# Expert results weighted on leaving PSUM and scattered with an add onto the residual, the second bias as a matmul

## The chip, the cores and the metric

The kernel runs on one core of one Trainium2 chip. The metric is the device time of one execution in microseconds; lower is better.

## The reference, cut to what matters

A graph convolution and an attention mixer give a residual stream `x` of 2500 nodes by 256 features. The change lies in what follows, a mixture of 8 experts with two of them per node:

```python
xt = _layernorm(x)                                  # (2500, 256)
probs = softmax(xt @ Wr + br)                       # 8 experts
top_p, top_idx = top_k(probs, 2)
weights = top_p / top_p.sum(-1, keepdims=True)
xn = (xt - mean) * rsqrt(var + eps)
xe = xn[None] * ln_g[:, None] + ln_b[:, None]       # per expert
h = gelu(einsum('end,edh->enh', xe, W1) + b1)       # hidden size 1024
y = einsum('enh,ehd->end', h, W2) + b2
out = x + (weights * y[chosen two experts]).sum()   # per node
```

The kernel computes only the two chosen experts of each node.

## The kernel before, in words

Everything lies in one SBUF tensor `mem` (in the profile every tile of it is called `mem`) and one PSUM tensor `ps` of eight banks. Each engine has its own hand-written program, and semaphores order them. Products of fp32 numbers are made of three fp16 products (`three`, lines 1217 to 1221): each operand is split into a high half and a low half, so most TensorE rows carry the lines 1219 to 1221.

**Residual.** After the graph layers `acc` (20 tiles of 128 nodes by 256) holds the residual `x` in SBUF. A normalised copy goes to `xn2` and, by five SyncE stores (line 384), to the DRAM table `xrows`.

**Router.** VectorE finds the two experts of each node (lines 840 to 880) and gives each (node, choice) pair a slot: a place among 128 in one of up to 47 blocks, each block belonging to one expert. To turn this round, from slots to nodes, five chunks of 512 nodes are taken (lines 882 to 898): VectorE makes one-hot tables of the place (`hot_p`) and of the block (`hot_b`), multiplies the latter by the node's low number (`hot_n[:, :, 1]`) and by its high number (`hot_n[:, :, 0]`, line 896), and TensorE multiplies the tables (line 1472, 94 columns), so that bank 5 of `ps` holds the node of each slot. A second choice has its number raised by 2560, so that it gets another row. Lines 907 to 914 make `x_row` (which row of `xrows` a slot reads) and `y_row` (which row it writes) and raise `rows_known`. Lines 917 to 919 make the gate weights `wgt` from an exponential made on ScalarE. A barrier of all engines (line 309) follows.

**Expert loop.** 44 blocks of 128 slots, in pairs, with two buffers (u = 0, 1). For block b:

- GpSimd gathers the block's rows from `xrows` (`gather`, line 492) and later scatters the results (`scatter`, line 497). Its order, written out, is: `gather(0)` to `gather(3)`, then for each b `gather(b + 4)` and `scatter(b)`.
- TensorE transposes the rows (`turn`, line 1485), makes the hidden layer (`hidden`: 48 products of 128 columns) and the output (`outward`: 24 products of 256 columns). Its order is `turn(b + 2)`, `hidden(b + 1)`, `outward(b)`.
- ScalarE applies GELU to `hidden` in eight pieces (line 1199), when the whole of it is done (`e_h`), and copies the high half (line 1204).
- VectorE copies the next expert's first weights (`fetch`, line 946), scales and splits the input (`widen`), makes the low half of the GELU (`low`, line 950) and evicts the output with the second bias added (`result`, line 957). The second bias lies as `b2_all` in all 128 partitions, from a load of 1 MB (line 387).

**Tail.** The results lie in `yrows` in DRAM, one row per (node, choice) pair. After a barrier SyncE loads both rows of each node (lines 397 and 399), VectorE multiplies each by its gate weight and adds it to `acc` (lines 994 and 995), and SyncE stores `acc` to `out` (lines 403 to 405).

Of the kernel before, what the change touches and what calls it, by code (L numbers as in the profile page):

```python
# [13 lines left out]
P = 128  # L14
# [62 lines left out]
def build(nc, I, out):  # L77
    ctx = contextlib.ExitStack()
    with ctx:
# [15 lines left out]
        yrows = nc.dram_tensor("yrows", (TOPK * NP + SLOTS, D), F32).ap()  # L95
# [136 lines left out]
        b2_all = view(NE * EW, [NE, D], F32)  # L232
# [16 lines left out]
        node_hi, node_lo, y_free = small([NC, TOPK, 4], F16), small([1]), small([NB])  # L249
        TQ = 4 * TOPK  # L250
        place_hot = [view(WR_B + 20480, [TQ // 2, P, 2], F16), small([TQ // 2, P, 2], F16)]
        blk_hot = [small([TQ // 2, NB, 2], F16) for _ in range(2)]
        blk_node = [small([TQ // 2, 2, NB, 2], F16) for _ in range(2)]
        slot_i, place_f, slot_blk = small([NC * TQ], I32), small([NC, TQ], F16), small([NC, TQ], F16)
        found, second, unused = small([NB]), small([NB]), small([NB])
# [13 lines left out]
        x_row, y_row = small([NB], U32), small([NB], U32)  # L269
        assert rt[0] <= R_B + 4096, rt[0]  # L270
# [12 lines left out]
        y1, y2 = view(0, [NT, D], F32), view(NT * D * 4, [NT, D], F32)  # L283
# [58 lines left out]
        def _(sp):  # L342
# [48 lines left out]

            for c in range(NC):
                for q, y_ in enumerate((y1, y2)):
                    rows = min(512, N - c * 512)
                    full = rows // P
                    r0 = q * NP + c * 512
                    sp.dma_start(y_[:, 4 * c:4 * c + full, :], yrows[r0:r0 + full * P, :].rearrange("(t p) d -> p t d", p=P)).then_inc(S(f"y_in{c}"), 16)
                    if rows % P:
                        sp.dma_start(y_[0:LAST, NT - 1, :], yrows[r0 + full * P:r0 + rows, :]).then_inc(S(f"y_in{c}"), 16)
            for c in range(NC):  # L400
                sp.wait_ge(S("final"), 4 * (c + 1))
                if c < NC - 1:
                    sp.dma_start(out[c * 512:(c + 1) * 512, :].rearrange("(t p) d -> p t d", p=P), acc[:, 4 * c:4 * c + 4, :]).then_inc(S("out"), 16)
            sp.dma_start(out[4 * (NC - 1) * P:(NT - 1) * P, :].rearrange("(t p) d -> p t d", p=P), acc[:, 4 * (NC - 1):NT - 1, :]).then_inc(S("out"), 16)
            sp.dma_start(out[(NT - 1) * P:N, :], acc[0:LAST, NT - 1, :]).then_inc(S("out"), 16)
            sp.wait_ge(S("out"), 16 * (NC + 1))

        @block.gpsimd
        def _(pool):
# [71 lines left out]
            pool.iota(y_free, [[P, NB]], base=TOPK * NP + 1, channel_multiplier=1, allow_small_or_imprecise_dtypes=True)  # L481
            pool.iota(node_hi, [[512, NC], [NP, TOPK], [P, 4]], base=0, channel_multiplier=0, allow_small_or_imprecise_dtypes=True)
# [37 lines left out]
            pool.nop()  # L520
            barrier(pool)
# [7 lines left out]
        def _(v):  # L529
# [350 lines left out]
            step(v.tensor_copy(place_f.rearrange("p c q -> p (c q)"), slot_i))  # L880

            for c in range(NC):
# [12 lines left out]
                v.tensor_scalar(hot_n[:, :, 1], hot_b, node_lo[:, 0:1], None, ALU.mult)  # L895
                v.tensor_tensor(hot_n[:, :, 0], hot_b, spread(node_hi[:, c].rearrange("p q t -> p (q t)"), NB), ALU.mult).then_inc(S("place"), 1)
# [9 lines left out]
            v.wait_ge(S("found"), NC)  # L906
            step(v.tensor_copy(unused, ps[:, 5, 0:NB]))
            step(v.tensor_tensor(found, ps[:, 5, NB:2 * NB], unused, ALU.add))
            v.tensor_scalar(second, found, NP + 0.5, -float(NP), ALU.is_gt, ALU.mult)
            step(v.tensor_scalar(unused, found, 0.5, None, ALU.is_lt))  # L910
            step(v.tensor_tensor(unused, unused, y_free, ALU.mult))
            step(v.tensor_tensor(second, second, found, ALU.add))
            v.scalar_tensor_tensor(y_row, found, -1.0, unused, ALU.add, ALU.add)
            v.tensor_scalar(x_row, second, -1.0, 0.0, ALU.add, ALU.max).then_inc(S("rows_known"), 1)  # L914
            v.wait_ge(S("blk_e"), 1)
            v.wait_ge(S("wexp"), 1)
            step(v.tensor_scalar(wgt[:, 0], wgt[:, 1], 1.0, None, ALU.add))
            step(v.reciprocal(wgt[:, 0], wgt[:, 0]))
            step(v.tensor_tensor(wgt[:, 1], wgt[:, 1], wgt[:, 0], ALU.mult))
# [32 lines left out]
            def result(b, bb, u):  # L952
                e = v.value_load(blk_e[0:1, bass.ds(b, 1)], min_val=0, max_val=NE - 1)
                v.wait_ge(S("e_yp"), b + 3)
                if bb is not None:
                    v.wait_ge(S(f"e_y{u}"), 16 * bb)
                v.scalar_tensor_tensor(y_out[:, u:u + 1], ps[:, 6 + u:7 + u, 0:D], 1.0 / WS, b2_all[:, bass.ds(e, 1), :], ALU.mult, ALU.add).then_inc(S("e_out"), 1)  # L957

            v.wait_ge(S("b2_in"), 16)
# [3 lines left out]
            fetch(1, 1)  # L963
            low(0, 0)

            def two_blocks(bb, stores):
# [3 lines left out]
                result(2 * bb, stores, 0)  # L970
# [3 lines left out]
                result(2 * bb + 1, stores, 1)  # L974

            two_blocks(0, None)
            with v.Fori(1, NPAIR - 1) as bb:
                two_blocks(bb, bb)
            low(NB_MAIN - 1, 1)
            result(NB_MAIN - 2, NPAIR - 1, 0)  # L980
            result(NB_MAIN - 1, NPAIR - 1, 1)
            with v.If(blocks(v) > NB_MAIN):
                for b in range(NB_MAIN, NB):
                    fetch(b, b % 2)
                    widen(b, b % 2)
                    low(b, b % 2)
                    result(b, b // 2, b % 2)
# [570 lines left out]
```

## Time and profile before

| | us |
|---|---|
| median of three runs | 977.66 (973.69 to 979.37) |
| the profiled execution | 976.79 |
| its span | 975.2 |
| TensorE busy in the span | 817.8 (84%) |
| VectorE busy | 559.4 (57%) |
| ScalarE busy | 363.5 (37%) |
| GpSimd busy | 171.6 (18%) |

The span is what the profiler saw of the core's program; the execution's time is 1.6 us longer. PE is TensorE's matmuls, PEld its weight loads, DVE VectorE, ACT ScalarE, POOL GpSimd and SP SyncE; a q behind the name means the engine's sequencer (waits, branches, the issue of DMAs). L1219 is line 1219. A row in the order of time has its start, its duration, the engine, the line, what it writes and reads, and in brackets how long the engine had been idle and what ended that. PEclk 1.00 stands for 2.4 GHz and 0.50 for 1.2 GHz. The last columns of a stretch are the busy share of the 16 DMA engines and the GB/s that they moved.

### The profile page before, as it was taken

How to read it: one execution, taken by the hardware profiler on the slowest of the kernel's cores; microseconds unless marked ns; L12 is line 12 of the kernel's file. 1: busy time of each engine (PE TensorE's matmuls, PEld its weight loads, DVE VectorE, ACT ScalarE, POOL GpSimd, SP SyncE). 2: the span in 40 equal slices, each digit the busy share in tenths (PEclk: the TensorE clock that was granted, in tenths of full speed). 3: DMA queues.
4: the chain of work that ended last, by engine and by line, in shares of the span. 5: the costliest groups of instructions: out<-in, count | busy, mean ns of one | idle time of the engine just before them, and what ended most of it. 6: DMA issues, size and time to landing. Idle time of an engine off the chain costs nothing. (4 is left out here: it accounts for less than half of the span.)

```text
span 975.2 us, 19347 instructions
## 1 busy us (share of the span) xinstructions
PE 817.8 (84%) x6513; PEld 537.8 (55%) x6514; DVE 559.4 (57%) x1054; ACT 363.5 (37%) x828; POOL 171.6 (18%) x173
## 2 busy tenths in 40 slices
PE   0689966897899999999999998553999999999920
PEld 0545543454344444444444446552899999999910
DVE  6888975555282152221521258687577777777707
ACT  0567747433011021010210231850556556556510
POOL 6200000000011000011000011101244444444310
PEclk9799959998999999999999999555999999999975
DMA  9000000000000000000001343901011111111118
GB/s 294 13 1 1 2 1 1 1 2 1 0 1 0 1 0 1 0 0 1 0 1 43 135 166 132 321 1 65 29 43 52 45 43 48 48 43 51 35 49 286
DMA packets 33200, 47.68 MB, mean 49 GB/s; under 512 B 3692, under 2 KB 27752, under 8 KB 33032
## 3 DMA queue, kind: packets, MB, share of 16 engines
q1 hardware_dynamic: 27776, 34.82, 10.6%
q0 software_dynamic: 4544, 12.20, 3.9%
q8 instruction: 25, 0.41, 0.2%
q10 hardware_dynamic: 840, 0.13, 0.1%
q14 instruction: 15, 0.12, 0.0%
HBM read 36.18 MB, written 10.95 MB: 48 GB/s over the span
## 5 line engine op out<-in xcount | busy, mean ns | idle before, releaser
L1219 PE MATMUL ps<-mem 128*128 128x128 f16 (+3 forms) x1376 | 330.6, 266 | 12.8 <-DVE mem L950 4.4
L1220 PE MATMUL ps<-mem 128*128 128x128 f16 (+3 forms) x1376 | 332.1, 265 | 0.0
L1221 PE MATMUL ps<-mem 128*128 128x128 f16 (+3 forms) x1376 | 331.5, 265 | 0.0
L1412 PE MATMUL ps<-mem 128*128 (+2 forms) x1200 | 257.3, 376 | 1.9 <-issue 1.9
L1412 PEld LDWEIGHTS ps<-mem 128*128 128x128 f16 x1200 | 117.8, 98 | 139.0 <-issue 4.8
L1219 PEld LDWEIGHTS ps<-mem 128*128 128x128 f16 (+1 forms) x1376 | 135.3, 98 | 54.7 <-issue 11.8
L1221 PEld LDWEIGHTS ps<-mem 128*128 128x128 f16 (+1 forms) x1376 | 135.7, 99 | 32.5 <-issue 1.1
L1220 PEld LDWEIGHTS ps<-mem 128*128 128x128 f16 (+1 forms) x1376 | 135.4, 98 | 31.6 <-issue 0.7
L1199 ACT ACTIVATE mem<-ps,mem 128x128 f32<-128x128 f32 x352 | 95.8, 383 | 109.3 <-PE ps L1221 109.3
L476 POOL TENSOR_TENSOR mem<-mem 128x512 f32<-128x512 f32 (+1 forms) x30 | 37.7, 1277 | 512.2 <-ACT mem L1150 286.2
L789 DVE TENSOR_TENSOR mem<-ps,mem 128x512 f32 (+2 forms) x30 | 19.0, 674 | 189.5 <-PE ps L1412 188.8
L1155 ACT ACTIVATE mem<-mem 128x512 f32 (+2 forms) x30 | 18.1, 620 | 230.2 <-DVE mem L795 230.2
L497 POOL DMA_INDIRECT yrows<-mem x44 | 65.6, 1490 | 133.7 <-DVE mem L957 133.7
L950 DVE TENSOR_TENSOR mem<-mem 128x1024 f16<-128x1024 f32 x44 | 53.9, 1226 | 50.9 <-ACT mem L1204 50.9
L1073 ACT ACTIVATE mem<-ps 128x320 f16<-128x320 f32 x160 | 61.1, 434 | 35.3 <-PE ps L1264 32.4
L1264 PE MATMUL ps<-mem 128*128 128x80 f16 x640 | 46.0, 210 | 32.2 <-ACT mem L1073 22.2
L946 DVE COPY mem<-mem 128x4096 f16 x44 | 54.5, 1238 | 18.4 <-PE ps L1221 11.7
L1264 PEld LDWEIGHTS ps<-mem 128*128 128x128 f16 x640 | 31.6, 103 | 49.8 <-ACT mem L1073 27.7
L492 POOL DMA_INDIRECT mem<-xrows,mem x44 | 43.5, 988 | 76.3 <-DVE mem L914 54.7
L525 DVE SCALAR_TENSOR_TENSOR mem<-ps,mem 128x256 f32 (+1 forms) x60 | 25.4, 424 | 43.2 <-ACT mem L1118 43.2
L640 DVE TENSOR_TENSOR mem<-mem 128x2048 f16<-128x2048 f16 x40 | 48.6, 1216 | 0.0
L1118 ACT ACTIVATE mem<-ps 128x256 f32 (+1 forms) x60 | 22.8, 383 | 68.3 <-PE ps L1354 36.2
(260 smaller groups left out, 798.6 us busy)
## 6 DMA issues: line engine op xcount, KB each, us to landing
mem<-L_ffn_W SPq DMA_DIRECT2D x16, 1024.0 KB, 7.6
mem<-yrows SPq DMA_DIRECT2D x8, 512.0 KB, 7.3
xrows<-mem SPq DMA_DIRECT2D x5, 512.0 KB, 8.8
out<-mem SPq DMA_DIRECT2D x4, 512.0 KB
mem<-x SPq DMA_DIRECT2D x2, 768.0 KB, 4.9
mem<-L_gnn_W SPq DMA_DIRECT2D x3, 512.0 KB, 9.5
mem<-L_gnn_Wf SPq DMA_DIRECT2D x4, 256.0 KB, 9.6
mem<-L_ffn_b SPq DMA_DIRECT2D x1, 1024.0 KB, 4.8
```

Source lines behind the costliest of these rows:

```text
L492: pool.indirect_dma_start(out=x_in[:, b % 2], out_offset=None, in_=xrows, in_offset=bass.IndirectOffsetOnAxis(ap=x_row[:, b:b + 1], axis=0 ...
L497: pool.indirect_dma_start(out=yrows, out_offset=bass.IndirectOffsetOnAxis(ap=y_row[:, b:b + 1], axis=0), in_=y_out[:, b % 2], in_offset=No ...
L640: v.tensor_tensor(src_hot[b % 2], iota_p.rearrange("p (o n) j -> p o n j", o=1).to_broadcast([P, BG // 2, P, 2]), lo_b.to_broadcast([P, BG ...
L946: v.tensor_copy(w1_now[:, u].rearrange("p s k h -> p (s k h)"), mem[:, bass.ds(e * EWN + W1_HI, 2 * KD * H)]).then_inc(S("e_w1"), 1)
L950: v.tensor_tensor(h_lo[:, u], hf[:, u], h_hi[:, u], ALU.subtract).then_inc(S("e_lo"), 1)
L1073: a.activation(at[:, c * NT:(c + 1) * NT, o:o + UNIT * GW].rearrange("p s (g d) -> p s g d", d=GW), ps[:, 6 + u % 2, 0:UNIT * KEYS].rearra ...
L1199: ins = a.activation(hf[:, u, j], ps[:, 2 * u + j // 4, (j % 4) * P:(j % 4 + 1) * P], ACT.Gelu, bias=cols[:, bass.ds(KH * e + j, 1)], scal ...
L1219: pe.matmul(out_, w_hi, x_hi, start=first, stop=False)
L1220: pe.matmul(out_, w_hi, x_lo, start=False, stop=False)
L1221: return pe.matmul(out_, w_lo, x_hi, start=False, stop=last)
L1264: ins = pe.matmul(ps[:, 6 + u % 2, i * KEYS:(i + 1) * KEYS], src_hot[b % 2][:, k, :, j], key_hot[b % 2][:, k, :, j], start=True, stop=True)
L1412: ins = pe.matmul(ps[:, bass.ds(2 * (c % 2) + f, 1), 0:n], g_[:, s_, f * P:(f + 1) * P], at[:, bass.ds(c * NT + s_, 1), 0:n], start=s_ == ...
```

## The change

- The results no longer go to rows of their own but are added, row by row, to `ysum`, a DRAM table that SyncE fills with the residual at the start of the router. The scatter is an indirect DMA with an add, and `scatter(b)` waits until `scatter(b - 1)` has landed, since two blocks can hold the same node.
- The gate weight of each slot (`w_slot`) is found as the node number is: the one-hot product carries the high and low halves of the weight as well (`node_w`), 4 groups of 47 columns instead of 2. The gate weights are made ahead of the loop over chunks.
- The second bias is split into a high and a low row (`b2_rows`, rows 0 and 32 of 33), and one more product of 33 rows with a matrix of ones adds it in PSUM.
- The eviction is a ScalarE activation with `w_slot` as its scale; it stands between the GELUs of the next two blocks. GELU begins when half of `hidden` is done (`e_h_first`).
- The final barrier goes; GpSimd raises `y_sum`, and SyncE copies `ysum` to `out` in four DMAs from DRAM to DRAM.
- The order of gathers and scatters on GpSimd stays.

```diff
-        yrows = nc.dram_tensor("yrows", (TOPK * NP + SLOTS, D), F32).ap()
+        ysum = nc.dram_tensor("ysum", (NP + P, D), F32).ap()
...
             for q in range(NC):
+                sp.dma_start(ysum[q * 512:(q + 1) * 512, :].rearrange("(t p) d -> p t d", p=P), acc[:, 4 * q:4 * q + 4, :]).then_inc(S("sum_init"), 16)
+            sp.dma_start(ysum[NP:NP + P, :], acc[:, 0, :]).then_inc(S("sum_init"), 16)
+            for q in range(NC):
...
             sp.wait_ge(S("ew_lo"), 2 * NE)
-            sp.dma_start(b2_all, I["L0_ffn_b2"].rearrange("e d -> (e d)").partition_broadcast(P)).then_inc(S("b2_in"), 16)
+            sp.wait_ge(S("b2_zero"), 1)
+            for r in (0, 32):
+                sp.dma_start(b2_raw[r:r + 1, :], I["L0_ffn_b2"].rearrange("(o e) d -> o (e d)", o=1)).then_inc(S("b2_in"), 16)
             barrier(sp)
...
-            barrier(sp)
...
+            sp.wait_ge(S("y_sum"), 1)
+            for q in range(4):
+                r0, r1 = q * (N // 4), (q + 1) * (N // 4)
+                sp.dma_start(out[r0:r1, :].rearrange("(a b) d -> a (b d)", b=5), ysum[r0:r1, :].rearrange("(a b) d -> a (b d)", b=5)).then_inc(S("out"), 16)
+            sp.wait_ge(S("out"), 16 * 4)
...
             def scatter(b):
                 pool.wait_ge(S("e_out"), b + 3)
-                pool.indirect_dma_start(out=yrows, out_offset=bass.IndirectOffsetOnAxis(ap=y_row[:, b:b + 1], axis=0),
-                                        in_=y_out[:, b % 2], in_offset=None).then_inc(S(f"e_y{b % 2}"), 16)
+                if b:
+                    pool.wait_ge(S(f"e_y{(b - 1) % 2}"), 16 * ((b - 1) // 2 + 1))
+                pool.indirect_dma_start(out=ysum, out_offset=bass.IndirectOffsetOnAxis(ap=y_row[:, b:b + 1], axis=0),
+                                        in_=y_out[:, b % 2], in_offset=None, compute_op=ALU.add).then_inc(S(f"e_y{b % 2}"), 16)
+
+            pool.wait_ge(S("ew_lo"), 2 * NE)
+            pool.memset(b2_raw[0:33, :], 0.0).then_inc(S("b2_zero"), 1)
...
             gather(3)
+            pool.wait_ge(S("sum_init"), 16 * (NC + 1))
             for b in range(NB_MAIN):
...
-            pool.nop()
-            barrier(pool)
+            pool.sem_inc(S("y_sum"), 1)
...
+            v.wait_ge(S("wexp"), 1)
+            v.tensor_copy(node_w[:, :, :, 0, :].rearrange("p c k j -> p c k j"), w_hi.rearrange("p c q (k j) -> p c (q k) j", j=2))
+            step(v.tensor_scalar(wgt[:, 0], wgt[:, 1], 1.0, None, ALU.add))
+            step(v.reciprocal(wgt[:, 0], wgt[:, 0]))
+            step(v.tensor_tensor(wgt[:, 1], wgt[:, 1], wgt[:, 0], ALU.mult))
+            by_chunk = wgt.rearrange("p q (c t) -> p c q t", t=4)
+            step(v.tensor_copy(w_hi, by_chunk))
+            step(v.tensor_tensor(w_lo, by_chunk, w_hi, ALU.subtract))
+            v.tensor_copy(node_w[:, :, :, 1, :], w_hi.rearrange("p c q (k j) -> p c (q k) j", j=2))
+            step(v.tensor_copy(node_w[:, :, :, 2, :], w_lo.rearrange("p c q (k j) -> p c (q k) j", j=2)))
...
-                v.tensor_scalar(hot_n[:, :, 1], hot_b, node_lo[:, 0:1], None, ALU.mult)
-                v.tensor_tensor(hot_n[:, :, 0], hot_b, spread(node_hi[:, c].rearrange("p q t -> p (q t)"), NB), ALU.mult).then_inc(S("place"), 1)
+                v.tensor_scalar(hot_n[:, :, 3], hot_b, node_lo[:, 0:1], None, ALU.mult)
+                v.tensor_tensor(hot_n[:, :, 0:3], hot_b.rearrange("p k (g n) j -> p k g n j", g=1).to_broadcast([P, TQ // 2, 3, NB, 2]),
+                                node_w[:, c].rearrange("p k g (o j) -> p k g o j", o=1).to_broadcast([P, TQ // 2, 3, NB, 2]), ALU.mult).then_inc(S("place"), 1)
...
-            def result(b, bb, u):
...
+            v.wait_ge(S("b2_hi"), 1)
+            v.scalar_tensor_tensor(b2_rows[32:33, :], b2_raw[32:33, :], WS, b2_rows[32:33, :], ALU.mult, ALU.subtract).then_inc(S("b2_lo"), 1)
             low(0, 0)
...
-            barrier(v)
-            for t in range(NT):
-                n = P if t < NT - 1 else LAST
-                if t % 4 == 0:
-                    v.wait_ge(S(f"y_in{t // 4}"), 16 * TOPK * (1 if t < NT - 4 else 2))
-                step(v.scalar_tensor_tensor(acc[0:n, t], y1[0:n, t], wgt[0:n, 0, t:t + 1], acc[0:n, t], ALU.mult, ALU.add))
-                v.scalar_tensor_tensor(acc[0:n, t], y2[0:n, t], wgt[0:n, 1, t:t + 1], acc[0:n, t], ALU.mult, ALU.add).then_inc(S("final"), 1)
...
             a.preload_act_table(ACT.Gelu)
+            a.wait_ge(S("b2_in"), 2 * 16)
+            a.activation(b2_rows[0:33, :], b2_raw[0:33, :], ACT.Copy, scale=WS).then_inc(S("b2_hi"), 1)
...
-                a.wait_ge(S("e_h"), b + 3)
+                a.wait_ge(S("e_h_first"), b + 1)
                 a.wait_ge(S("e_lo"), b + 1)
                 for j in range(KH):
+                    if j == KH // 2:
+                        a.wait_ge(S("e_h"), b + 3)
...
+            def result(b, stores, u):
+                a.wait_ge(S("e_yp"), b + 3)
+                if stores is not None:
+                    a.wait_ge(S(f"e_y{u}"), 16 * stores)
+                a.activation(y_out[:, u], ps[:, 6 + u, 0:D], ACT.Identity, scale=w_slot[:, bass.ds(b, 1)]).then_inc(S("e_out"), 1)
+
+            def two_blocks(bb, stores):
                 gelu(2 * bb + 1, 1)
+                result(2 * bb, stores, 0)
+                gelu(2 * bb + 2, 0)
+                result(2 * bb + 1, stores, 1)
...
-                    ins = pe.matmul(ps[:, 5, 0:2 * NB].rearrange("p (g n) -> p g n", n=NB), place_hot[c % 2][0:n, i // 2, :, i % 2], blk_node[c % 2][0:n, i // 2, :, :, i % 2],
+                    ins = pe.matmul(ps[:, 5, 0:4 * NB].rearrange("p (g n) -> p g n", n=NB), place_hot[c % 2][0:n, i // 2, :, i % 2], blk_node[c % 2][0:n, i // 2, :, :, i % 2],
...
-                                j == 0, j == KH - 1)
-                ins.then_inc(S("e_yp"), 1)
+                                j == 0, False)
+                pe.matmul(ps[:, 6 + u, 0:D], onesq[0:33, :], b2_rows[0:33, bass.ds(e * D, D)], start=False, stop=True).then_inc(S("e_yp"), 1)
...
+            pe.wait_ge(S("b2_lo"), 1)
             with pe.Fori(0, NPAIR - 1) as bb:
```

Left out of the diff are the tile layouts, the index constants and the steps behind the loop over chunks, where `w_slot` is added up and the second-choice correction goes (eight short VectorE steps up to `rows_known` before and after).

## Rows read from the trace of the kernel before

**Rows 1.** Chain of waits, 926 to 976 us: start us, us, what

```profile
935.22 3.49 DMA yrows<-mem
939.86 7.18 POOLq L309
```

**Rows 2.** Last store in the order of time, and SyncE's longest wait behind it

```profile
971.40 0.40 SPq L405 DMA_DIRECT2D out<-mem  x1
...
SPq L79 <- DMA out<-mem: 2.8, 1, 2.8
```

**Rows 3.** Stretches: us, PE, PEld, DVE, ACT, POOL, PEclk, DMA, GB/s

```profile
700.00:920.00 220.00, 219.83 (x2900) 203.61 (x2898) 162.72 (x274) 126.14 (x351) 96.48 (x77) 1.00 0.14 46
618.00:622.00 4.00, 0.70 (x4) 0.30 (x2) 0.56 (x2) 4.00 (x10) 0.00 (x0) 0.50 1.05 388
634.00:640.00 6.00, 6.00 (x32) 6.00 (x31) 5.79 (x3) 6.00 (x5) 0.00 (x0) 0.50 0.00 0
953.00:956.00 3.00, 0.00 (x0) 0.00 (x0) 2.86 (x8) 0.00 (x0) 0.00 (x0) 0.50 1.10 349
```

**Rows 4.** VectorE in order of time, end of the router: start us, us

```profile
667.75 0.35 DVE L896 TENSOR_TENSOR mem<-mem 128x376 f16<-128x376 f16 x1
...
669.33 0.20 DVE L907 COPY mem<-ps 128x47 f32<-128x47 f32 x1
...
670.73 0.18 DVE L914 TENSOR_SCALAR mem<-mem 128x47 uint32<-128x47 f32 x1
670.82 0.17 DVE L917 TENSOR_SCALAR mem<-mem 128x20 f32<-128x20 f32 x1
...
671.34 0.18 DVE L919 TENSOR_TENSOR mem<-mem 128x20 f32<-128x20 f32 x1
```

**Rows 5.** VectorE groups, 640 to 680 us: busy us, mean ns

```profile
L767 DVE SCALAR_TENSOR_TENSOR mem<-mem 128x2048 f16<-128x2048 f32 x4 | 9.2, 2290 | 0.3
L894 DVE TENSOR_TENSOR mem<-mem 128x1024 f16<-128x1024 f16 x5 | 3.5, 692 | 0.2
...
L896 DVE TENSOR_TENSOR mem<-mem 128x376 f16<-128x376 f16 x5 | 1.7, 348 | 0.0
...
L900 DVE TENSOR_TENSOR mem<-mem 128x376 f32<-128x376 f32 x1 | 0.5, 543 | 0.0
...
L878 DVE TENSOR_SCALAR mem<-mem 128x40 int32<-128x40 int32 x1 | 0.2, 178 | 0.0
```

**Rows 6.** TensorE in order of time, last selection matmuls and first transpose

```profile
668.16 0.81 PE L1472 MATMUL ps<-mem 128*128 128x94 f16 x8 [0.68 <-DVE mem L896]
675.99 0.47 PE L1485 MATMUL ps<-mem 128*128 128x128 f32 x1 [7.03 <-SPq L309]
```

**Rows 7.** ScalarE groups, whole span: busy us, mean ns

```profile
L1137 ACT ACTIVATE mem<-mem 128x2048 f16<-128x2048 f32 x16 | 30.3, 1904 | 1.4 <-DVE mem L767 1.4
L1118 ACT ACTIVATE mem<-ps 128x256 f32 x40 | 15.1, 383 | 32.2 <-PE ps L1221 32.2
```

**Rows 8.** ScalarE in order of time, start of the loop

```profile
675.96 1.28 ACT L1192 ACT_TABLE_LOAD   x1 [22.12 <-SPq L309]
685.69 2.18 ACT L1199 ACTIVATE mem<-ps,mem 128x128 f32<-128x128 f32 x8 [8.44 <-PE ps L1221]
```

**Rows 9.** Waits, 680 to 935 us: total us, times, longest us

```profile
PE ps L1219 <- DVE mem L950: 4.4, 2, 2.3
```

**Rows 10.** TensorE in order of time, one block of the loop

```profile
850.54 0.38 PE L1485 MATMUL ps<-mem 128*128 128x128 f32 x2
...
854.04 0.27 PE L1220 MATMUL ps<-mem 128*128 x1
854.15 0.27 PE L1221 MATMUL ps<-mem 128*128 x1
...
856.23 0.38 PE L1485 MATMUL ps<-mem 128*128 128x128 f32 x2
```

**Rows 11.** Scatters of line 497: from issue to landing

```profile
DMA to landing us min/median/max: 2.4/2.8/3.5
```

More of the change, by code:

```diff
@@ L248, in build @@
         iota_pos, iota_blk = small([P, 2], F16), small([NB, 2], F16)
-        node_hi, node_lo, y_free = small([NC, TOPK, 4], F16), small([1]), small([NB])
+        node_w, node_lo = small([NC, 4 * TOPK // 2, 3, 2], F16), small([1])
+        w_hi, w_lo = small([NC, TOPK, 4], F16), small([NC, TOPK, 4], F16)
         TQ = 4 * TOPK
-        place_hot = [view(WR_B + 20480, [TQ // 2, P, 2], F16), small([TQ // 2, P, 2], F16)]
+        place_hot = [view(WR_B + 20480 + 2048 * i, [TQ // 2, P, 2], F16) for i in range(2)]
         blk_hot = [small([TQ // 2, NB, 2], F16) for _ in range(2)]
-        blk_node = [small([TQ // 2, 2, NB, 2], F16) for _ in range(2)]
+        blk_node = [small([TQ // 2, 4, NB, 2], F16) for _ in range(2)]
         slot_i, place_f, slot_blk = small([NC * TQ], I32), small([NC, TQ], F16), small([NC, TQ], F16)
-        found, second, unused = small([NB]), small([NB]), small([NB])
         assert rt[0] <= RC_B + 13824
@@ L269, in build @@
         x_row, y_row = small([NB], U32), small([NB], U32)
+        w_slot, y_free, found, unused = small([NB]), small([NB]), small([NB]), small([NB])
         assert rt[0] <= R_B + 4096, rt[0]
@@ L386, in _ @@
             sp.wait_ge(S("ew_lo"), 2 * NE)
-            sp.dma_start(b2_all, I["L0_ffn_b2"].rearrange("e d -> (e d)").partition_broadcast(P)).then_inc(S("b2_in"), 16)
+            sp.wait_ge(S("b2_zero"), 1)
+            for r in (0, 32):
+                sp.dma_start(b2_raw[r:r + 1, :], I["L0_ffn_b2"].rearrange("(o e) d -> o (e d)", o=1)).then_inc(S("b2_in"), 16)
             barrier(sp)
-            barrier(sp)
[L392 to L406, printed above, removed]
+            sp.wait_ge(S("y_sum"), 1)
[3 more added lines that the diff above has]
+            sp.wait_ge(S("out"), 16 * 4)
         @block.gpsimd
@@ L879, in _ @@
             v.tensor_copy(slot_blk.rearrange("p c q -> p (c q)"), slot)
-            step(v.tensor_copy(place_f.rearrange("p c q -> p (c q)"), slot_i))
+            v.tensor_copy(place_f.rearrange("p c q -> p (c q)"), slot_i)
+            v.wait_ge(S("wexp"), 1)
[8 more added lines that the diff above has]
+            step(v.tensor_copy(node_w[:, :, :, 2, :], w_lo.rearrange("p c q (k j) -> p c (q k) j", j=2)))
             for c in range(NC):
@@ L906, in _ @@
             v.wait_ge(S("found"), NC)
+            v.tensor_scalar(w_slot, ps[:, 5, 2 * NB:3 * NB], 1.0 / WS, None, ALU.mult)
             step(v.tensor_copy(unused, ps[:, 5, 0:NB]))
-            step(v.tensor_tensor(found, ps[:, 5, NB:2 * NB], unused, ALU.add))
-            v.tensor_scalar(second, found, NP + 0.5, -float(NP), ALU.is_gt, ALU.mult)
+            step(v.tensor_tensor(found, ps[:, 5, 3 * NB:4 * NB], unused, ALU.add))
+            v.scalar_tensor_tensor(w_slot, ps[:, 5, NB:2 * NB], 1.0 / WS, w_slot, ALU.mult, ALU.add)
+            v.tensor_scalar(x_row, found, -1.0, 0.0, ALU.add, ALU.max)
             step(v.tensor_scalar(unused, found, 0.5, None, ALU.is_lt))
             step(v.tensor_tensor(unused, unused, y_free, ALU.mult))
-            step(v.tensor_tensor(second, second, found, ALU.add))
-            v.scalar_tensor_tensor(y_row, found, -1.0, unused, ALU.add, ALU.add)
-            v.tensor_scalar(x_row, second, -1.0, 0.0, ALU.add, ALU.max).then_inc(S("rows_known"), 1)
+            v.scalar_tensor_tensor(y_row, found, -1.0, unused, ALU.add, ALU.add).then_inc(S("rows_known"), 1)
             v.wait_ge(S("blk_e"), 1)
[L916 to L919, printed above, removed]
             for i in range(IN_LAYER + EARLY + BESIDE, 2 * NE):
@@ L950, in low @@
                 v.tensor_tensor(h_lo[:, u], hf[:, u], h_hi[:, u], ALU.subtract).then_inc(S("e_lo"), 1)
-            def result(b, bb, u):
[L953 to L959, printed above, removed]
             widen(0, 0)
@@ L963, in _, with two_blocks @@
             fetch(1, 1)
+            v.wait_ge(S("b2_hi"), 1)
+            v.scalar_tensor_tensor(b2_rows[32:33, :], b2_raw[32:33, :], WS, b2_rows[32:33, :], ALU.mult, ALU.subtract).then_inc(S("b2_lo"), 1)
             low(0, 0)
-            def two_blocks(bb, stores):
+            def two_blocks(bb):
                 fetch(2 * bb + 2, 0)
@@ L973, in two_blocks @@
                 low(2 * bb + 2, 0)
[L974 to L978, printed above, removed]
+            with v.Fori(0, NPAIR - 1) as bb:
+                two_blocks(bb)
             low(NB_MAIN - 1, 1)
-            result(NB_MAIN - 2, NPAIR - 1, 0)
-            result(NB_MAIN - 1, NPAIR - 1, 1)
             with v.If(blocks(v) > NB_MAIN):
@@ L1204, in gelu @@
                 a.activation(h_hi[:, u], hf[:, u], ACT.Copy).then_inc(S("e_hi"), 1)
-            with a.Fori(0, NPAIR) as bb:
-                gelu(2 * bb, 0)
-                gelu(2 * bb + 1, 1)
+            def result(b, stores, u):
[4 more added lines that the diff above has]
+            def two_blocks(bb, stores):
+                gelu(2 * bb + 1, 1)
+                result(2 * bb, stores, 0)
+                gelu(2 * bb + 2, 0)
+                result(2 * bb + 1, stores, 1)
+            gelu(0, 0)
+            two_blocks(0, None)
+            with a.Fori(1, NPAIR - 1) as bb:
+                two_blocks(bb, bb)
+            gelu(NB_MAIN - 1, 1)
+            result(NB_MAIN - 2, NPAIR - 1, 0)
+            result(NB_MAIN - 1, NPAIR - 1, 1)
             with a.If(blocks(a) > NB_MAIN):
@@ L1211, in _ @@
                     gelu(b, b % 2)
+                    result(b, b // 2, b % 2)
             a.nop()
-            barrier(a)
         @block.tensor
@@ L1496, in hidden @@
                                     xe_hi[:, u, k], xe_lo[:, u, k], k == 0, k == KD - 1)
+                    if j == KH // 2 - 1:
+                        ins.then_inc(S("e_h_first"), 1)
                 ins.then_inc(S("e_h"), 1)
@@ L1527, in _ @@
             pe.nop()
-            barrier(pe)
 def lay_out(inputs):
```

10 lines of the change are left out of this document (4 added, 6 removed).

## The prediction

> **What bounds the kernel now.** I read the profile backwards from its end. The chain of waits shows the end: the last scatter is issued at 935.22 and lands 3.49 us later, GpSimd's drain of 7.18 us follows, and only then do the loads of `yrows` start; VectorE weights and adds tile by tile, and the last store is issued at 971.40, with SyncE waiting 2.8 us for it [rows 1, 2]. TensorE does nothing in all this. Then the table of stretches: between 700 and 920 us TensorE is busy 219.83 of 220 us at a granted clock of 1.00 (2.4 GHz), VectorE 162.72, ScalarE 126.14 [rows 3]. So the expert loop is bound by TensorE and the tail by a string of waits; ahead of the loop, the router is a chain of VectorE steps. Each part of the change is priced in its own stretch. Half a per cent, about 4.9 us, is what a measurement of this kernel can tell from no change.
>
> **Router, on the path.** Three small steps of the gate weights (L917 to L919), which now run behind `rows_known`, move ahead of the one-hot loop: 670.82 to 671.52, 0.7 us [rows 4]. Five new copies and a subtract of some 40 to 60 elements go with them; at the 178 ns of a 40-element step [rows 5], 0.9 us. In each of five chunks the one-hot product grows from 376 to 1128 elements. A product of 376 takes 348 ns and one of 1024 takes 692 [rows 5], 0.53 ns for each further element, so 0.75 us: 0.40 more, 2.0 in five. The operand now carries two broadcasts; if it ran at the pace of the fp32 comparison (543 ns for 376) it would take 1.63 us and the five 6.4 more. I take 2.0, the row with the same type and operation. TensorE's eight selection matmuls per chunk go from 94 to 188 columns; at 1.2 GHz, as the clock stands there, 8 x 94 columns are 0.63 us. The last chunk's start at 668.16 and take 0.81 us [rows 6], and VectorE needs them at 669.33 [rows 4]: 0.3 us shows. Behind that, eight short steps replace eight. The path to `rows_known`, to the gathers and through the barrier to the first transpose at 675.99 [rows 6] gets **3.9 us** longer (3.5 to 8).
>
> **Beside it.** SyncE first writes the residual to `ysum`: 2.75 MB, at 349 GB/s [rows 3] 7.9 us. The weight loads are already queued ahead of it, the stores of `xrows` behind it. Nothing moves between 634 and 640 us [rows 3] and `xrows` is wanted after 670.73 [rows 4], so the delay costs nothing; without that cover it would be 8 us. The second bias is cleared by GpSimd, loaded into two rows, split by ScalarE and VectorE. A full-width ScalarE split takes 1.90 us and the VectorE one 2.29 [rows 5, 7]. ScalarE waits 22.12 us ahead of the barrier and 8.44 after its table load [rows 8], which hides its part; VectorE's lies between the second weight copy and the first `low`, where it waits for ScalarE, and can delay the second `hidden` by 0.3 us, ahead of a TensorE wait of 2.3 us [rows 9] that takes it up. Zero; without the cover, 2.3.
>
> **Start and end of the loop.** GELU now starts when half of `hidden` is done. The eight activations take 2.18 us [rows 8]; four of them, 1.09 us, leave the path where TensorE waits for `low`. It waits so twice, 2.3 us the longer time [rows 9], before the first and before the last `outward`: **-2.2 us**. In between TensorE has no wait to give back.
>
> **In the loop, per block.** One product of 33 rows by 256 columns is added behind 24 of 256. Their pitch is 0.11 us (854.04 to 854.15) [rows 10], nothing says that fewer rows are cheaper, and its weights load beside the product ahead: 44 x 0.11, **+4.8 us**. The eviction moves from VectorE to ScalarE at about 0.38 us [rows 7], 17 us in 44, on an engine with 94 us idle in 220 [rows 3]. It waits for `outward`, and the next GELU is queued behind it, but that one is due only half a `hidden` later. Removing it from VectorE gains nothing, as TensorE is full. Gathers stood ahead of scatters before too: `gather(b + 4)` precedes `scatter(b)` in both, so that part of the title is no change.
>
> **The serial scatter.** New is that `scatter(b)` waits until `scatter(b - 1)` has landed, and that each row is read, added to and written. A plain scatter lands 2.8 us after issue (2.4 to 3.5) [rows 11]. With 0.3 us to wake GpSimd the chain is 3.1 us of a block's 5.7 (850.54 to 856.23) [rows 10] plus 0.1. Queued behind the wait is only `gather(b + 5)`, which is wanted almost three blocks later. What the add costs, no row shows: no less than nothing, and at most a second trip, 2.8 more. I take 1.0, nearer to nothing, since read and write of a row share one issue. So the chain has room and only the last scatter pays: **+1.0**. The Trainium skill (Collectives: The Full Stack, "The bandwidth ceiling: the fold count and why AG ≠ RS ≠ AR") says that an add in the DMA engines is slow for its two source reads, which halve the rate; by that the add lies nearer the upper end, and the sum would be 1.8 us more.
>
> **Tail.** From the landing of the last scatter (938.71) to the end of the span (975.2) there are 36.5 us, and all of it is replaced. GpSimd's count and branch stay, 1.15 us up to the drain [rows 1]; the barrier with its drain goes, since `y_sum` is signalled without one. Then 0.2 us to wake SyncE, 0.4 for the first issue, as for the last store, and 2.56 MB from DRAM to DRAM, at the 349 GB/s of the loads of `yrows` [rows 3] 7.4 us; 2.8 for the last landing [rows 2]; 0.6 to the end, as behind 971.40 + 0.40 + 2.8. That is 12.6, so **-23.9 us**.
>
> **Sum**: +3.9 - 2.2 + 4.8 + 1.0 - 23.9 = -16.4. The profiled execution took 976.8 us (span 975.2 and 1.6 around it), 0.9 below the median of 977.66. So 960.4 by the one, 961.3 by the other; I say **961**.
>
> **Rivals.** *The copy runs on a third of the DMA engines.* Each of the four copies has 125 pieces of 5 KB on either side; 128 partitions share out evenly over 16 engines, 125 pieces evenly only over 5. With five of 16 the 349 GB/s become 109 and the copy takes 23.5 us, 16.1 more: 977. At the best rate of a row, 388 GB/s [rows 3], 121 and 21.2 us: 975. For it speaks that four transfers in flight don't help if all use the same five; against it, that both sides are one unbroken run, which could be cut anew. No row has a copy between DRAM and DRAM, or an uneven one long enough to tell. The Trainium skill (DMA: Bandwidth & Descriptors, "Why a DMA increments its semaphore by 16 and not by 1") has this as a rule: the largest count up to 16 that divides the outermost size, here 5. By it the gain is gone; no run here shows it so far.
>
> *The scatter chain becomes the bound.* ScalarE's eviction waits for the scatter two blocks back, GELU is queued behind it, and TensorE waits for GELU. This decides from a chain of 5.8 us on, an add of 2.7. At two median trips, 2 x 2.8 + 0.3 = 5.9, it costs 0.1 x 43, 4 us, and the last scatter 1.8: 967. At two of the longest, 7.3, 1.5 x 43 = 65 and 2.5: 1029. The gain is eaten at a chain of 6.2. For it: the add is in no row. Against: 2.7 us of room on a 2.8 us trip.
>
> *The drain stays.* Should GpSimd still drain ahead of the signal, 7.2 us come back: 968. The code signals first.
>
> *The copy at half rate*, since it reads and writes DRAM at once: 7.4 more, 968.
>
> **How the numbers follow.** Forecast with the drain and half-rate cases 0.50 (961 by itself, 0.34; its own range 955 to 969 with the router's bounds); five engines 0.33, 971 to 980; scatter chain 0.17, nearly all above 980. Faster by over 0.5% is below 972.8: 0.48 from the first, 0.08 from the second, 0.02 from the third, 0.58. Slower, above 982.5: 0.14 from the chain and 0.02 from five engines with the router's upper bound, 0.16. The rest, 0.26, is no difference. The range 955 to 980 leaves out 0.03 below and 0.17 above.
>
> **What would show it.** Right: the last TensorE product about 6.5 us later, blocks 0.11 us longer, TensorE full, no wait of ScalarE on scatters, GpSimd's landing at 3 to 5 us, the copy over in 8 to 11 us at above 300 GB/s. A copy at about 110 GB/s makes the first rival; TensorE idle in each block behind `low`, with the scatter's wait as GpSimd's longest, makes the second. Wrong altogether would be a router path longer by more than 8 us or a loop in which TensorE pauses though the scatters land in time.

## The result, and the profile after

The changed kernel takes 967.28 us (median of four runs, 965.54 to 968.93), the kernel before in the same comparison 978.51 (973.69 to 979.51): a ratio of 0.9905 with a 95% interval of 0.9877 to 0.9933, so about 1% faster. 961 was forecast, 6 us less. The profiled execution took 965.54 us (span 963.6); the sums below are made in its trace.

The first view is the table of stretches, with the columns of [rows 3]. TensorE is as full in the loop as before, at the same clock, but with 2792 products in 220 us, where there were 2900: each block takes longer and no wait shows as idle time.

```profile
640.00:676.00 36.00, 13.54 (x69) 11.23 (x69) 30.89 (x128) 5.74 (x6) 2.78 (x2) 0.50 0.00 1
...
700.00:920.00 220.00, 220.00 (x2792) 196.38 (x2790) 143.56 (x223) 141.94 (x372) 127.44 (x74) 1.00 0.27 45
```

TensorE in order of time shows where. Ahead of the bias product (L1515) and behind it stand 0.21 us from start to start, where the products ahead have 0.11; then the transposes (L1491) take 0.27 to the next block's first product, where the kernel before needs 0.22. The block, from transposes to transposes, is 5.91 us (901.75, 907.65, 913.58); before, 5.52 and 5.76 by turns (901.27, 906.79, 912.55), 5.64 in the mean.

```profile
907.12 0.27 PE L1226 MATMUL ps<-mem 128*128 x1
907.23 0.27 PE L1227 MATMUL ps<-mem 128*128 x1
907.44 0.28 PE L1515 MATMUL ps<-mem 33*128 x1
907.65 0.44 PE L1491 MATMUL ps<-mem 128*128 128x128 f32 x2
907.92 0.22 PE L1225 MATMUL ps<-mem 128*128 128x128 f16 x1
```

The waits of TensorE from 680 to 945 us answer to [rows 9]: at `low` (L955) one short wait is left of two, and there is a new one for the low half of the second bias (L962). The wait for `fetch` (L951), 3.0 us, belongs to the loop's start.

```profile
PE ps L1225 <- DVE mem L951: 3.0, 1, 3.0
PE ps L1225 <- DVE mem L955: 0.9, 1, 0.9
PE ps L1491 <- DVE mem L962: 0.7, 1, 0.7
```

In the router, the rows of VectorE's groups and of TensorE that answer to [rows 5, 6]; the first transpose is now at 679.18.

```profile
L904 DVE TENSOR_TENSOR mem<-mem 128x1128 f16<-128x1128 f16 x5 | 3.7, 738 | 0.0
```

```profile
671.27 1.44 PE L1478 MATMUL ps<-mem 128*128 128x188 f16 x8 [0.44 <-DVE mem L904]
679.18 1.12 PE L1491 MATMUL ps<-mem 128*128 128x128 f32 x4 [6.47 <-POOLq L310]
```

The scatters (L493) land 4.7 us after issue, against 2.8 [rows 11], and hold GpSimd 1.55 us where nothing else runs, against 0.97.

```profile
L493 POOL DMA_INDIRECT ysum<-mem x44: 1552/2416/2571, 695.9 to 948.4; - x44
...
  ACT mem L1200: 100.2, 43
  DMA ysum<-mem: 3.2, 1
...
DMA to landing us min/median/max: 3.8/4.7/4.9
```

The two lines in the middle say what GpSimd waited for ahead of a scatter: 43 times the result from ScalarE, and only once, at the very end, the scatter before. So the chain of scatters bounds nothing in the loop.

The tail in order of time, GpSimd and SyncE: the last two scatters, then the copy's four issues.

```profile
943.68 1.55 POOL L493 DMA_INDIRECT ysum<-mem  x1 [3.96 <-ACT mem L1200]
948.39 1.55 POOL L493 DMA_INDIRECT ysum<-mem  x1 [3.15 <-DMA ysum<-mem]
```

```profile
953.23 2.55 SPq L399 DMA_DIRECT2D out<-ysum  x4
```

From the copy's first issue to the end of SyncE's wait are 10 us (7.4 behind the last issue). The DMA view of 953 to 962 us says how it was cut: 118 packets, 54 of them small, so 64 large ones for 2.56 MB, 40 KB each, 16 for each of the four copies.

```profile
DMA packets 118, 2.56 MB, mean 284 GB/s; under 512 B 54, under 2 KB 54, under 8 KB 54
...
out<-ysum SPq DMA_DIRECT2D x4, 625.0 KB, 6.4
```

**Where the time went.** The difference of the spans, 963.6 - 975.2 = -11.6 us, by stretches between the same steps of both traces:

| stretch | before | after | change | forecast |
|---|---|---|---|---|
| up to the first router step of VectorE | 645.79 | 644.75 | -1.0 | 0 |
| from there to the first transpose | 30.20 | 34.43 | +4.2 | +3.9 |
| waits of TensorE for `low` and for the bias | 4.4 | 1.6 | -2.8 | -2.2 |
| the other time to the last `outward` | 251.2 | 263.1 | +11.9 | +4.8 |
| last `outward` to the end of the last result | 3.4 | 3.5 | +0.1 | with the above |
| from there to the end | 40.3 | 16.2 | -24.1 | -22.9 |

The first row is no effect of the change: the same step began between 643 and 648 us in the runs below. What went wrong is the fourth row, 0.27 us for each block instead of 0.11.

### The profile page after: what moved, and what is told of

Same layout as the page of the kernel before. It is cut to its first block, busy times and chain, and to the rows that moved or that the text cites. A ratio compares the mean times of both kernels' runs of the same rounds, so it can differ in the third digit from the quotient of the medians.

```text
span 963.6 us, 19336 instructions
## 1 busy us (share of the span) xinstructions
PE 831.5 (86%) x6557; PEld 540.9 (56%) x6558; DVE 537.1 (56%) x976; ACT 391.0 (41%) x873; POOL 213.7 (22%) x174
## 4 chain that ended last, share of the span: by engine, by line
PE 81%; DVE 9%; ACT 5%; issue 2%; POOL 1%; SPq 1%; DMA 0%; POOLq 0%; DVEq 0%; ACTq 0%
PE ps L1418 26%; PE ps L1225 14%; PE ps L1226 14%; PE ps L1227 14%; PE ps L1270 3%; ACT mem L1059 2%; PE ps L1468 2%; PE ps L1491 2%; PE ps L1296 1%; PE ps L1515 1%; PE ps L1297 1%; PE ps L1462 1%; DVE mem L575 1%; PE ps L1286 1%; ACT mem L1161 1%
## 5 line engine op out<-in xcount | busy, mean ns | idle before, releaser
L493 POOL DMA_INDIRECT ysum<-mem x44 | 104.9, 2384 | 103.4 <-ACT mem L1200 100.2
L1189 ACT ACTIVATE mem<-ps,mem 128x128 f32<-128x128 f32 x352 | 100.5, 368 | 63.7 <-PE ps L1227 63.7
L955 DVE TENSOR_TENSOR mem<-mem 128x1024 f16<-128x1024 f32 x44 | 53.9, 1225 | 87.8 <-ACT mem L1194 87.8
L951 DVE COPY mem<-mem 128x4096 f16 x44 | 53.8, 1224 | 0.9 <-issue 0.9
L486 POOL DMA_INDIRECT mem<-xrows,mem x44 | 44.1, 1002 | 32.7 <-issue 12.5
```

Source lines behind the costliest of these rows:

```text
L486: pool.indirect_dma_start(out=x_in[:, b % 2], out_offset=None, in_=xrows, in_offset=bass.IndirectOffsetOnAxis(ap=x_row[:, b:b + 1], axis=0 ...
L493: pool.indirect_dma_start(out=ysum, out_offset=bass.IndirectOffsetOnAxis(ap=y_row[:, b:b + 1], axis=0), in_=y_out[:, b % 2], in_offset=Non ...
L951: v.tensor_copy(w1_now[:, u].rearrange("p s k h -> p (s k h)"), mem[:, bass.ds(e * EWN + W1_HI, 2 * KD * H)]).then_inc(S("e_w1"), 1)
L955: v.tensor_tensor(h_lo[:, u], hf[:, u], h_hi[:, u], ALU.subtract).then_inc(S("e_lo"), 1)
L1189: ins = a.activation(hf[:, u, j], ps[:, 2 * u + j // 4, (j % 4) * P:(j % 4 + 1) * P], ACT.Gelu, bias=cols[:, bass.ds(KH * e + j, 1)], scal ...
```

## The experiments

All start from the changed kernel unless said otherwise. Since the stages ahead of the router end up to 4.7 us apart from run to run, single times are read with the block beside them. Theory A was that a weight load of 33 rows does not lie beside the product ahead of it; B, that the register arithmetic for the expert's columns delays it; C, that something else of the change slows TensorE.

**1. The bias product with 128 rows** (all other rows zero)

```diff
-pool.memset(b2_raw[0:33, :], 0.0).then_inc(S("b2_zero"), 1)
+pool.memset(b2_raw[:, :], 0.0).then_inc(S("b2_zero"), 1)
-a.activation(b2_rows[0:33, :], b2_raw[0:33, :], ACT.Copy, scale=WS).then_inc(S("b2_hi"), 1)
+a.activation(b2_rows[:, :], b2_raw[:, :], ACT.Copy, scale=WS).then_inc(S("b2_hi"), 1)
-pe.matmul(ps[:, 6 + u, 0:D], onesq[0:33, :], b2_rows[0:33, bass.ds(e * D, D)], start=False, stop=True).then_inc(S("e_yp"), 1)
+pe.matmul(ps[:, 6 + u, 0:D], onesq, b2_rows[:, bass.ds(e * D, D)], start=False, stop=True).then_inc(S("e_yp"), 1)
```

> The bias product gets all 128 rows of weights and columns (the rows other than 0 and 32 are zero), so that its weight load has the form of the products beside it; the result stays the same. Theory A (a 33-row weight load does not lie beside the product ahead of it, and that costs about 0.1 us ahead of the product and 0.1 us behind it): the block falls from 5.91 to 5.70 to 5.75 us, and the whole by 7 to 9 us, to about 958 us. Theory B (the register arithmetic for the column address of the expert's bias delays the load): the block stays at 5.91 and the time at 966 to 968 us. Theory C (not the product but GELU in halves or the eviction on ScalarE slows TensorE): also 5.91.

Measured: 959.43 us, block 5.66 (900.66, 906.30, 911.97). In order of time, TensorE now goes through the product at the pitch of its neighbours, 0.11 us ahead and 0.10 behind it:

```profile
906.09 0.27 PE L1227 MATMUL ps<-mem 128*128 x1
906.20 0.27 PE L1515 MATMUL ps<-mem 128*128 x1
906.30 0.38 PE L1491 MATMUL ps<-mem 128*128 128x128 f32 x2
906.53 0.22 PE L1225 MATMUL ps<-mem 128*128 128x128 f16 x1
```

The weight loads show the same. In the changed kernel the load starts 0.20 us behind the product ahead (907.23), in run 1 together with it (906.09):

```profile
907.43 0.09 PEld L1515 LDWEIGHTS ps<-mem 33*128 33x128 f16 x1 [0.21 <-issue]
```

```profile
906.09 0.10 PEld L1515 LDWEIGHTS ps<-mem 128*128 128x128 f16 x1
```

Four times the rows and a quarter of a microsecond less: as A has it, and against B and C.

**2. The columns of expert 0 always**

```diff
-b2_rows[0:33, bass.ds(e * D, D)]
+b2_rows[0:33, 0:D]
```

> The bias product always takes the columns of expert 0 (each block gets the second bias of expert 0, a changed computation), so no address is computed for it. Theory A: the block stays at 5.91 us and the time at 966 to 968 us. Theory B: the 60 ns of register arithmetic and what waits for them go, the block falls by 0.1 to 0.2 us and the time by 4 to 9 us. Theory C: 5.91.

Measured: 963.99 us, block 5.91 (900.51, 906.43, 912.32). The 2 us less than the changed kernel's 965.5 to 968.9 lie mostly ahead of the loop, whose first transposes stand at 678.09. B falls.

**3. No bias product**

```diff
-        j == 0, False)
-pe.matmul(ps[:, 6 + u, 0:D], onesq[0:33, :], b2_rows[0:33, bass.ds(e * D, D)], start=False, stop=True).then_inc(S("e_yp"), 1)
+        j == 0, j == KH - 1)
+ins.then_inc(S("e_yp"), 1)
```

> The bias product is left out (no second bias in the result); all else stays. Theories A and B: the block returns to 5.62 us as in the kernel before, and the time falls by 44 times 0.29 = 13 us, to about 954 us. Theory C: the block stays above 5.7 us.

Measured: 953.09 us, block 5.53 (902.62, 908.15, 913.68). Two blocks are few for a difference of some hundredths, so here are the means over all blocks that start between 705 and 918 us: 5.630 us before, 5.905 in the changed kernel, 5.658 in run 1 and 5.542 here. That is not back at the 5.63 of before, but 0.09 below it. So the product costs 5.905 - 5.542 = 0.36 us with 33 rows and 5.658 - 5.542 = 0.12 with 128, close to the 0.11 that the forecast took; and the change gives back 0.09 per block elsewhere. The loop of the kernel before had a wait that the forecast passed over: TensorE's weight loads waited for VectorE's low half of the gathered rows, in every second block (the waits of the kernel before, 700 to 920 us):

```profile
PEld ps L1219 <- DVE mem L940: 4.5, 19, 0.3
```

No such row is left in the same view of this run or of the changed kernel. Runs 10 to 12 look for what removed it.

**4. A plain scatter** (rows overwritten: neither the residual nor the sum of two experts is in the result)

```diff
-in_=y_out[:, b % 2], in_offset=None, compute_op=ALU.add)
+in_=y_out[:, b % 2], in_offset=None)
```

> The scatter overwrites its rows instead of adding to them (the residual and the sum of two experts are left out of the result); the wait for the scatter before stays. If the add costs only at the end: landing falls from 4.7 to about 2.8 us and the issue alone from 1.55 to 1.0, the block stays at 5.91 us, and the time falls by 2 to 3 us. Rival: the add's second read of each row also slows the loop (weights arrive later or DMA engines are shared): the block falls by 0.05 us or more, and the time by over 4 us.

Measured: 962.88 us, block 5.91, issue alone 0.97, landing

```profile
DMA to landing us min/median/max: 2.4/3.3/3.4
```

So the add is 1.4 us of the landing at the median, and 0.58 of that is GpSimd's own issue (1.55 against 0.97). From the end of the last result (946.00) to the end of the span there are 14.9 us against 16.2: 1.3 in the tail, less than the 2 to 3 expected; the rest of the shorter time lies ahead of the loop (first transposes 677.90). The add does not touch the loop.

**5. GELU from the whole of `hidden`**

```diff
-a.wait_ge(S("e_h_first"), b + 1)
+a.wait_ge(S("e_h"), b + 3)
```

(with the second wait in the middle of the eight and the signal behind half of `hidden` taken out)

> GELU starts only when all of hidden is done, as in the kernel before; all else is the changed kernel. The prediction's term: the waits of TensorE at the first and at the last outward come back (about 1.1 us each, 2.2 together; the changed kernel has 0.0 and 0.9), the block in between stays at 5.91 us, and the time is 2 us longer than the changed kernel's. Rival: the early start is also what keeps ScalarE's result of the block ahead in time for the scatter in the loop; then blocks get longer by 0.1 us or more, and the time by over 5 us.

Measured: 970.10 us, block 5.90. TensorE's waits for `low` (L955, by its numbers here) are back to 3.0 us in two, against 0.9:

```profile
PE ps L1223 <- DVE mem L955: 3.0, 2, 2.0
```

That is 2.1 of the 2.2 forecast. The rest lies in the tail: scatter 42 is issued at 944.63 and scatter 43 only at 952.45, 7.8 us later, where the changed kernel has 4.7 (943.68 to 948.39). Ahead of the loop 0.5 us is gained; 2.1 + 3.1 - 0.5 are the 4.7 of the span, within 0.2 us (968.1 against 963.6). The rival falls.

**6 and 7. The product with 64 rows, and with 32** (7 leaves out the low half of the second bias)

```diff
-onesq[0:33, :], b2_rows[0:33, bass.ds(e * D, D)]
+onesq[0:64, :], b2_rows[0:64, bass.ds(e * D, D)]
```

(32 for 64 in the other; the rows that are cleared and copied ahead of the loop are widened too, to 64 and to 128)

> The bias product takes 64 rows of weights and columns in place of 33 (128 rows brought the block from 5.91 to 5.65 us). If any product of fewer than 128 rows pays for the change of its form: the block is at 5.91 us. If only a count of rows that is odd, or no multiple of 32, pays: 5.65 us.

> The bias product takes 32 rows, with the high half of the second bias alone (its low half, row 32, is left out). If any product of fewer than 128 rows pays: the block is at 5.91 us, as with 33. If what counts is that the count is a multiple of 32: 5.65 us.

Measured: 970.01 and 967.49 us, blocks 5.90 (903.55, 909.45, 915.34) and 5.90 (901.29, 907.20, 913.09). TensorE in order of time, with 64 rows:

```profile
909.03 0.27 PE L1227 MATMUL ps<-mem 128*128 x1
909.23 0.28 PE L1515 MATMUL ps<-mem 64*128 x1
909.45 0.44 PE L1491 MATMUL ps<-mem 128*128 128x128 f32 x2
909.72 0.22 PE L1225 MATMUL ps<-mem 128*128 128x128 f16 x1
```

The same gaps as with 33. It is not the odd count: each of the three counts below 128 pays the same price. That the load waits rather than the product is read from its row: in the changed kernel the weight load of L1515 is the only one with a wait in each block, 0.2 us and for nothing that the profile can name (waits of the weight loads, 680 to 945 us).

```profile
PEld ps L1515 <- issue: 9.1, 43, 0.2
```

**8. Each scatter ahead of the gather**

```diff
-if b + 4 < NB_MAIN:
-    gather(b + 4)
 scatter(b)
+if b + 4 < NB_MAIN:
+    gather(b + 4)
```

> In the loop each scatter stands ahead of the gather again, with the changed kernel's waits. A gather then waits behind the scatter's wait for ScalarE's result (4.9 us at most) and starts about 2.4 us later than now. If gathers have slack (they serve a block two further on): block 5.91 us, no wait of TensorE for a gathered row, the same time within 1 us. Rival: the gather lands too late for the transposes, TensorE waits 0.5 us or more in each block, and the time is over 20 us longer.

Measured: 987.28 us, 20 longer; the rival has it, though TensorE waits in every second block and not in each (mean block 6.38 us). The waits of TensorE from 680 to 970 us:

```profile
PE ps L1491 <- DMA mem<-xrows,mem: 16.8, 22, 1.9
```

GpSimd and TensorE in order of time show how little a gather has left in this order: issued at 803.76, wanted at 806.06 and not there until 806.66.

```profile
803.76 1.00 POOL L486 DMA_INDIRECT mem<-xrows,mem  x1 [0.31 <-issue]
```

```profile
806.66 0.43 PE L1491 MATMUL ps<-mem 128*128 128x128 f32 x2 [0.60 <-DMA mem<-xrows,mem]
```

In the changed kernel the gather that stands behind the same scatter is the next block's, so it has one block (5.9 us) more.

**9. The version to keep**: run 1 with TensorE's wait for the low half of the second bias moved from ahead of the loop to ahead of the first `outward` (the loop's first pass is written out for that)

```diff
-pe.wait_ge(S("b2_lo"), 1)
-with pe.Fori(0, NPAIR - 1) as bb:
+turn(2, 1, 0)
+hidden(1, 1)
+pe.wait_ge(S("b2_lo"), 1)
+outward(0, 0)
...
+with pe.Fori(1, NPAIR - 1) as bb:
```

> The changed kernel with the bias product of 128 rows, and TensorE's wait for the low half of the second bias moved from ahead of the third transposes to ahead of the first outward. Theory A of the first run: block 5.65 us and 11 us less in the loop, 0.7 us less at the loop's start (the wait of 0.67 us ahead of the third transposes goes); about 955 to 957 us, against 967.3 of the changed kernel and 978.5 of the kernel before. Rival: the wait for the low half comes back whole at the first outward: 0.7 us more than that.

Measured: 956.05 us (five runs, 953.66 to 957.50) against 977.53 (nine runs, 975.06 to 979.58); ratio 0.9783 with an interval of 0.9763 to 0.9804. So it beats the kernel before, and its five runs lie below the four of the changed kernel (965.54 to 968.93). Block 5.66 (902.90, 908.56, 914.21). The moved wait gave nothing: the one for L962 is gone, and one of 0.87 us for `low` stands at the first `outward`, as the rival says.

```profile
690.67 0.28 PE L1225 MATMUL ps<-mem 128*128 x1 [0.87 <-DVE mem L955]
```

From the first transpose to there it is 12.97 us (677.70 to 690.67), and 12.95 in the changed kernel (679.18 to 692.13). The gain is the 128 rows.

**10. The result on VectorE again**, in its old place in the queue (run 1 otherwise)

```diff
-a.activation(y_out[:, u], ps[:, 6 + u, 0:D], ACT.Identity, scale=w_slot[:, bass.ds(b, 1)]).then_inc(S("e_out"), 1)
+v.tensor_scalar(y_out[:, u], ps[:, 6 + u, 0:D], w_slot[:, bass.ds(b, 1)], None, ALU.mult).then_inc(S("e_out"), 1)
```

> The changed kernel with the bias product of 128 rows, and the result taken out of the accumulator by VectorE, in the place of its queue where the kernel before had it. If VectorE freed of it is what took away the waits of TensorE for the low half of the gathered rows (4.5 us between 700 and 920 us in the kernel before): those waits come back, and the block goes from 5.65 to 5.7 to 5.8 us. Rival: these waits had another cause (the scatter order or GELU in halves took them away): the block stays at 5.65 us.

Measured: 961.11 us with the first transposes late, at 682.39; block 5.65 (901.99, 907.64, 913.29), and no wait for the low half of the gathered rows.

**11 and 12. The same two edits undone one by one, without the bias product** (the block is then shortest, and the wait likeliest): 11 is run 3 with the result on VectorE, 12 is run 3 with GELU from the whole of `hidden`; the edits are those of runs 10 and 5.

> The bias product is left out (no second bias in the result) and the result is taken out by VectorE in its old place, GELU in halves stays. Without the product and with the result on ScalarE the block was 5.53 us, 0.09 less than in the kernel before, where TensorE waited 0.24 us in every second block for VectorE's low half of the gathered rows. If VectorE freed of the result took that wait away: it comes back, block 5.62 us. If GELU in halves took it away: 5.53 us and no such wait.

> The bias product is left out (no second bias in the result) and GELU starts only when all of hidden is done; the result stays on ScalarE. If GELU in halves took the 0.24 us wait in every second block away: block 5.62 us, waits of TensorE for the low half of the gathered rows of some 4.5 us between 700 and 920 us. If VectorE freed of the result did: 5.53 us and no such wait. If both this and the run beside it show 5.53, either of the two edits is enough.

Measured: 952.71 us and block 5.53 (900.20, 905.72, 911.26); 953.34 us and block 5.56 (901.23, 906.78, 912.34). Over the blocks from 705 to 918 us both have a mean of 5.54, as run 3 has. In neither does the wait come back. So with either edit undone alone it stays away.

The rows in order of time say why. In the kernel before, the low half of the gathered rows (L940) is done at 907.15, 0.36 us behind the start of the transposes at 906.79, and the first weight load of `hidden` waits for it:

```profile
906.72 0.43 DVE L940 TENSOR_TENSOR mem<-mem 128x256 f16<-128x256 f32 x1
```

```profile
907.20 0.10 PEld L1219 LDWEIGHTS ps<-mem 128*128 128x128 f16 x1 [0.27 <-DVE mem L940]
```

In run 11 the same step (L945) is done at 904.50, 1.2 us ahead of the transposes at 905.72, and in run 12 at 906.09, 0.7 us ahead of those at 906.78. VectorE comes to it by `low`, which waits for ScalarE's GELU, then `result`, then `fetch`. With GELU in halves `low` starts about 1.1 us earlier against the transposes (run 11). Without `result` it takes 1.23 us from `low` to `fetch` (902.21 to 903.44 in run 12) where it took 2.17 (902.32 to 904.49). Either gives more than the 0.27 us that was missing. This is read from the traces: with both edits undone the changed kernel was not run, nor was the third difference, the waits of GpSimd, taken apart.

**The tail's scatter of changing length.** Scatter 43 was issued 4.5 to 5.4 us behind scatter 42 in most traces with the add, but 6.7, 7.8, 6.9 and 6.5 in runs 1, 5, 6 and 7. In run 6 the DMA view of 949.3 to 950.4 us, when nearly all rows of scatter 42 had been moved, has this:

```profile
q8 instruction: 1, 0.02, 11.6%
q0 software_dynamic: 4, 0.00, 8.6%
q14 instruction: 1, 0.01, 2.6%
```

Nine of its packets (four here and five in the 1.4 us after) came with and behind a load of instructions. In the changed kernel's own trace all 144 row packets of that stretch had been moved by 947.6 us, and a load of instructions came in the 0.8 us after. That the load held up the rows is an inference from their order; no run took it away.

## Why the prediction was right or wrong

Faster, and inside the range, by the mechanism that was forecast. The time itself was missed by 6 us, and the largest cause is one term: the bias product cost 11 us more than the forecast gave it. That only 6 of them show is luck. A wait that the forecast denied gave back 3.9, and the waits at the loop's ends, the tail and the stages ahead of the router came out 2.8 shorter together than forecast.

**The bias product: mis-sized.** The step "44 x 0.11, +4.8 us" rests on "nothing says that fewer rows are cheaper, and its weights load beside the product ahead". The second half failed: among products of 128 rows, one of 33, 64 or 32 rows costs 0.36 us, and one of 128 rows 0.12. Over 44 blocks that is 0.36 x 44 = 15.8, against which the vanished wait for L940 gives back 0.09 x 43 = 3.9; together they are the 11.9 of the table's fourth row. The last product, which was to come 6.5 us later, comes 12.5 later (946.59 against 934.09). The pitch in [rows 10] was that of 128-row products, and it held for these; I carried it over to a form that no row of that stretch showed.

**The loop had something to give back: wrong.** "In between TensorE has no wait to give back" and "removing it from VectorE gains nothing, as TensorE is full". The busy time of 219.83 in 220 us [rows 3] was read as full; the wait of 0.24 us stands in the weight loads' row of the view of waits, not in the matmuls', and turns up as blocks of 5.52 and 5.76 by turns. One block in [rows 10] cannot show that. By runs 11 and 12 the eviction on ScalarE is enough to remove it, and so is GELU in halves.

**Router: right.** +4.2 against +3.9. The product of 1128 elements took 738 ns where 348 + 0.40 us had been worked out; the slower pace for two broadcasts did not come. The last selection matmuls took 1.44 us against 0.81, so 0.6 and not 0.3.

**GELU: right, with a cover that was lost.** Run 5 gives 2.1 for the -2.2. The waits fell by 2.8 in all because the last one shrank by 1.4 [rows 9], and the first gave way to the wait of 0.7 for the bias's low half, for which "zero" was said with TensorE's wait as its cover: that wait was the one that the same change removed.

**The scatter: mechanism right, size off.** The add is 1.4 us of the landing by run 4, between the 0 and 2.8 taken as bounds. By the page of the Trainium skill that was set against the row (Collectives: The Full Stack, "The bandwidth ceiling: the fold count and why AG ≠ RS ≠ AR") it lies nearer the upper end; 1.4 is the middle. The landing of 4.7 holds 0.5 more that the plain scatter with the same wait has too (3.3 against 2.8). Room was left: ScalarE never waited, and in run 3, with blocks of 5.54, GpSimd still waited for the result. The gather behind the wait has less slack than "almost three blocks": run 8 took one block away and TensorE waited in every second one.

**Tail: right.** From the last landing (948.39 + 3.9) to the end 11.3 us against 12.6, the whole stretch -24.1 against -22.9. The signal goes out without the drain; GpSimd's drain is still there, 3.98 us from 953.2 on, but beside the copy.

**The rivals.** Five of 16 engines: no. The 64 packets of 40 KB are 16 pieces of each unbroken copy, whatever the 125 pieces in which it was written. Here the measurement differs from what the rule of the Trainium skill (DMA: Bandwidth & Descriptors, "Why a DMA increments its semaphore by 16 and not by 1") would give when it is applied to the written size 125. That rule goes by the size that the instruction carries, which no row shows; for the copy as written the measurement decides. The scatter chain as the bound: no. The drain: no. Half the rate: no; from 955 to 961 us the copy moved 347 GB/s, and issue to last landing took 10 us where 0.4 + 7.4 + 2.8 had been reckoned.

## What to carry to other kernels

A small product in a full stream of TensorE should have the form of its neighbours: zero rows up to 128 cost nothing here, and leaving them out cost a quarter of a microsecond each time. A busy share near 100% does not say that a loop has nothing to gain: list the starts of several blocks, and read the weight loads' waits beside the matmuls'. A wait that hides a new step is no cover if the same change removes it.

## What the runs showed of the hardware that had not been expected

Three row counts below 128 (32, 33 and 64) all cost 0.36 us per product between 128-row products at 2.4 GHz, and 128 rows 0.12. An indirect scatter of 128 rows of 1 KB that adds lands 1.4 us later than a plain one and needs 0.58 us more of GpSimd. A copy of 2.56 MB within DRAM took 10 us from issue to landing, in pieces of 40 KB that the kernel had not written.
